# Four fused GNN layers: scores from two row groups, split products in the GIN layer, a layer norm without its scale, and a new step order

## The diff under test

- Scores: queries and keys of even heads are laid in rows 0 to 31, those of odd heads in rows 32 to 63 (3 parts x 8 heads = 24 rows, and 3 rows of ones). The four matmuls of a pair of heads read 32 rows each, in turn from the two row groups, and are issued together once both maxima of the two heads before are taken.
- GIN: the product with the Gram matrix and the four with W1 are each three fp32r products of high and low halves in place of one fp32 product. ScalarE makes the high half of z, GpSimd the low one.
- Layer 1: the first of its two norms only centres and clamps at 0; the second one's guard becomes 1e-5 times the variance plus 1e-10, by one small operation. A scale (Ln, Exp) and a pass over 512 columns go.
- Fewer, wider operations: `proj_evac` takes het and gate in one 256-wide add, `h3_bias` and `residual_bias` one operation each for four. `features_low` moves from VectorE to GpSimd and reads SBUF.
- Order: the second half of layer 1 (`mix1`, `hop1` and what follows) goes from the end of step t to the start of step t+1, with much else reordered on every engine; `keep_warm` counts are new.

```diff
             def proj_evac(t, r):
...
-                dve.tensor_copy(het[:, r, :], ps_e[:, D:2 * D])
-                dve.tensor_tensor(gate[:, r, :], ps_e[:, 2 * D:3 * D], bt_rows[:, :], ALU.add)\
+                dve.tensor_tensor(het_gate[:, r, :], ps_e[:, D:3 * D], bt_rows[:, :], ALU.add)\
                     .then_inc(e_proj.semaphore, 1)
...
-            def normed_x0(t, p):
-                apply(t, 2, h1_e, X[p], mv_e, rs_e, e_rs, e_xn)
-            def relu1(t):
-                dve.wait_ge(e_xn.semaphore, e_xn.at(t, 2))
-                dve.tensor_scalar(h1_e[:, :, :], h1_e[:, :, :], 0.0, None, ALU.max).then_inc(e_h1.semaphore, 1)
+            def centred_x0(t, p):
+                dve.wait_ge(e_mv.semaphore, e_mv.at(t, 2))
+                for r in range(R):
+                    last = dve.tensor_scalar(h1_e[:, r, :], X[p][:, r, :], mv_x[:, r, 0:1], 0.0, ALU.subtract, ALU.max)
+                last.then_inc(e_h1.semaphore, 1)
             def stats_h1(t):
                 dve.wait_ge(e_h1.semaphore, e_h1.at(t))
-                stats_e(t, 3, h1_e)
+                stats_e(t, 3, h1_e, mv_e)
+                dve.wait_ge(e_mv.semaphore, e_mv.at(t, 3))
+                dve.scalar_tensor_tensor(out=mv_e[:, :, 1], in0=mv_x[:, :, 1], scalar=1e-5, in1=mv_e[:, :, 1],
+                                         op0=ALU.mult, op1=ALU.add).then_inc(e_mv.semaphore, 1)
...
             def h3_bias(t, q):
...
-                for r in range(R):
-                    last = dve.scalar_tensor_tensor(out=ZH[q][:, r, :], in0=xn_l[:, r, :], scalar=0.0,
-                                                    in1=bfin_rows[:, :], op0=ALU.max, op1=ALU.add)
-                last.then_inc(l_zh.semaphore, 1)
-            def features_low(t):
-                dve.wait_ge(l_ht.semaphore, l_ht.at(t))
-                dve.scalar_tensor_tensor(out=ht_low[:, :], in0=ps_l[0][:, :], scalar=0.0,
-                                         in1=ht_high[:, :].bitcast(fp32), op0=ALU.max, op1=ALU.subtract)\
-                    .then_inc(l_low.semaphore, 1)
+                dve.scalar_tensor_tensor(out=ZH[q][:, :, :], in0=xn_l[:, :, :], scalar=0.0,
+                                         in1=bfin_rows[:, :].unsqueeze(1).to_broadcast([P, R, D]),
+                                         op0=ALU.max, op1=ALU.add).then_inc(l_zh.semaphore, 1)
...
+            def features_low(t):
+                pool.wait_ge(l_ht.semaphore, l_ht.at(t))
+                pool.tensor_tensor(ht_low[:, :], ht_l[:, :], ht_high[:, :].bitcast(fp32), ALU.subtract)\
+                    .then_inc(l_low.semaphore, 1)
+            def z_low(t):
+                pool.wait_ge(l_zt.semaphore, l_zt.at(t))
+                pool.tensor_tensor(zt_low[:, :], zt[:, :], zt_high[:, :].bitcast(fp32), ALU.subtract)\
+                    .then_inc(l_zlow.semaphore, 1)
...
             def zt_evac(t):
                 act.wait_ge(l_z_ps.semaphore, l_z_ps.at(t))
+                act.activation(zt_high[:, :], ps_l[1][:, :], ACT.Copy)
                 act.activation(zt[:, :], ps_l[1][:, :], ACT.Copy).then_inc(l_zt.semaphore, 1)
...
+            def split_product(dst, high, low):
+                mm(dst, high, zt_high[:, :], stop=False)
+                mm(dst, low, zt_high[:, :], start=False, stop=False)
+                return mm(dst, high, zt_low[:, :], start=False)
             def quadratic(t):
-                pe.wait_ge(l_zt.semaphore, l_zt.at(t))
-                mm(ps_l[0][:, :], gram[:, :], zt[:, :]).then_inc(l_kz_ps.semaphore, 1)
+                pe.wait_ge(l_zlow.semaphore, l_zlow.at(t))
+                split_product(ps_l[0][:, :], gram_high[:, :], gram_low[:, :]).then_inc(l_kz_ps.semaphore, 1)
...
             def hidden(t, b):
...
-                mm(ps_l[b % 2][:, :], w1_sb[:, b * P:(b + 1) * P], zt[:, :]).then_inc(l_hid_ps.semaphore, 1)
+                cols = slice(b * P, (b + 1) * P)
+                split_product(ps_l[b % 2][:, :], w1_high[:, cols], w1_low[:, cols]).then_inc(l_hid_ps.semaphore, 1)
...
-            def scores(pair, u, j, q):
-                g, h = u // GPG, 2 * (u % GPG) + j
-                if u == 0 and j == 0:
+            def scores(pair, u, q):
+                g, k = divmod(u, GPG)
+                if u == 0:
                     pe.wait_ge(l_rows.semaphore, l_rows.at(pair))
-                if due(h_max.at(pair, 2 * u + j - 1)):
-                    pe.wait_ge(h_max.semaphore, h_max.at(pair, 2 * u + j - 1))
+                if due(h_max.at(pair, 2 * u)):
+                    pe.wait_ge(h_max.semaphore, h_max.at(pair, 2 * u))
                 for i in range(HALVES):
-                    last = mm(ps_s[j][:, i * N:(i + 1) * N], qk_cols[q][:, g * N + i * P:g * N + (i + 1) * P],
-                              key_rows[q][:, h, g * N:(g + 1) * N])
-                last.then_inc(h_qk.semaphore, 1)
+                    for j in range(2):
+                        rows = slice(GROUP * j, GROUP * (j + 1))
+                        last = mm(ps_s[j][:, i * N:(i + 1) * N], qk_cols[q][rows, g * N + i * P:g * N + (i + 1) * P],
+                                  key_rows[q][rows, k, g * N:(g + 1) * N])
+                last.then_inc(h_qk.semaphore, 2)
...
             def body(t, p, known):        # TensorE
                 early, late, heads, tail = (mine(known, back) for back in range(4))
                 if tail:
-                    scores(t - 3, 6, 0, 1 - p)
-                    scores(t - 3, 6, 1, 1 - p)
+                    head_transpose(t - 3, 1, 0)
+                if late:
+                    mix1(t - 1, 0)
+                if tail:
+                    head_transpose(t - 3, 1, 1)
+                    scores(t - 3, 5, 1 - p)
+                    attend(t - 3, 0, 1, 1 - p)
+                if late:
+                    mix1(t - 1, 1)
+                if tail:
+                    attend(t - 3, 1, 0, 1 - p)
+                    head_transpose(t - 3, 2, 0)
+                if late:
+                    hop1(t - 1, 1 - p)
+                if tail:
                     attend(t - 3, 1, 1, 1 - p)
+                    head_transpose(t - 3, 2, 1)
...
```

More of the change, by code:

```diff
@@ L55, in four_layer_gnn_kernel @@
     QROWS = 96
+    GROUP = 32
+    ROWS = 3 * HEADS
     SLOPE = 0.01
@@ L88, in four_layer_gnn_kernel @@
         rmsw_row = sb("rmsw_row", [1, HID])
-        gram = sb("gram", [P, D])
+        gram_high = sb("gram_high", [P, D], fp32r)
+        gram_low = sb("gram_low", [P, D], fp32r)
+        w1_high = sb("w1_high", [P, HID], fp32r)
+        w1_low = sb("w1_low", [P, HID], fp32r)
         gram_lin = sb("gram_lin", [P, 1])
@@ L122, in four_layer_gnn_kernel @@
         qk_cols = [sb(f"qk_cols{i}", [QROWS, 2 * N], bf16) for i in range(2)]
-        key_rows = [sb(f"key_rows{i}", [QROWS, HEADS, 2 * N], bf16) for i in range(2)]
+        key_rows = [sb(f"key_rows{i}", [2 * GROUP, HEADS // 2, 2 * N], bf16) for i in range(2)]
         st_e = sb("st_e", [P, R, 6])
         mv_e = sb("mv_e", [P, R, 2])
+        mv_x = sb("mv_x", [P, R, 2])
         lv_e = sb("lv_e", [P, R])
@@ L155, in four_layer_gnn_kernel @@
         zt = sb("zt", [P, R * P])
+        zt_high = sb("zt_high", [P, R * P], fp32r)
+        zt_low = sb("zt_low", [P, R * P], fp32r)
         hid = sb("hid", [P, HB, R * P])
@@ L210, in four_layer_gnn_kernel @@
         p_w1t = sem("p_w1t")
+        p_even = sem("p_even")
+        p_pick = sem("p_pick")
+        p_scaled = sem("p_scaled")
+        p_halves = sem("p_halves")
         adj_in = [sem(f"adj_in{i}") for i in range(2)]
@@ L400, in residual_bias @@
                     pool.wait_ge(l_x2.semaphore, l_x2.at(tl - 1))
[L401 to L404, removed]
+                pool.tensor_tensor(x_b2[:, :, :], X[q][:, :, :], b2_rows[:, :].unsqueeze(1).to_broadcast([P, R, D]), ALU.add)\
+                    .then_inc(l_xb.semaphore, 1)
             carried = [0]
@@ L479, in body @@
                 early, late, heads, tail = (mine(known, back) for back in range(4))
+                if heads:
+                    residual_bias(t - 2, p)
                 if tail:
+                    normalise(t - 3, 3)
                     normalise(t - 3, 4)
+                if late:
+                    residual1(t - 1, 1 - p)
+                if heads:
+                    features_low(t - 2)
+                if late:
+                    diagonal(t - 1, 1 - p)
+                if tail:
                     normalise(t - 3, 5)
-                if late:
-                    mask(t - 1, 1 - p)
-                if tail:
                     normalise(t - 3, 6)
@@ L493, in body @@
                 if late:
-                    residual_bias(t - 1, 1 - p)
+                    z_low(t - 1)
+                if tail:
+                    normalise(t - 3, 7)
+                    final_out(t - 3, 0, 1 - p)
                 if heads:
                     normalise(t - 2, 0)
-                if tail:
-                    final_out(t - 3, 0, 1 - p)
-                if heads:
                     normalise(t - 2, 1)
```

(182 more changed lines are left out.)

342 lines of the change are left out of this document (155 added, 187 removed).

## The program it belongs to

```python
def reference(x, adj, ...):
    h = relu(LN(x)); x = x + L0(h, adj)     # gated high/low-pass, ELU
    h = relu(LN(x)); x = x + L1(h, adj)     # LN again with gamma/beta, normalised Laplacian, softplus
    h = relu(LN(x)); x = x + L2(h, adj)     # GIN: agg = eps*h + adj@h; silu(rms(agg@W1+b1)*w)@W2+b2, hidden width 512
    h = relu(LN(x)); x = x + L3(h, adj)     # 8-head attention, below
def L3(feats, adj_mat, ...):
    feat_proj = (feats @ fc_w + fc_b)        # 8 heads of 128
    logits = q + k.T                         # q = feat_proj @ q_w + q_b, k = feat_proj @ k_w + k_b, per head
    masked = leaky_relu(logits + (1 - adj_mat) * -1e9, 0.01)
    out = softmax(masked) @ feat_proj
    return sigmoid(out @ fp_w + fp_b + feats)
```

## Where the time went without the edit

| what | value |
|---|---|
| time, median of 3 | 973.0 us (972.39 to 973.01) |
| profiled execution, its own time / span | 972.47 us / 970.7 us |
| busy over the span | PE 96%, DVE 88%, ACT 84%, POOL 66% |
| busy in a stretch of 50 us with four pairs live (450 to 500 us) | PE 49.17, DVE 47.86, ACT 45.89, POOL 35.54 us |
| chain that ended last | DVE 48%, PE 33%, issue 10%, ACT 4%, POOL 3% |
| score matmul, 96 rows x 256 columns bf16, 512 of them | 273 ns each, from start to modelled end |
| granted TensorE clock over the span | 0.99 |

### Its profile

The page is one execution under the profiler, slowest core; times in us unless marked ns, Lnnn a source line. Parts: engine busy times, 40 slices in busy tenths (PEclk is TensorE's granted clock), DMA queues, the critical chain, the costliest instruction groups (busy, mean ns, idle before and its releaser), DMA issues.

```text
span 970.7 us, 21141 instructions
## 1 busy us (share of the span) xinstructions
PE 932.3 (96%) x6556; PEld 794.5 (82%) x6556; DVE 859.0 (88%) x3554; ACT 812.1 (84%) x2289; POOL 636.0 (66%) x968
## 2 busy tenths in 40 slices
PE   6999999999999999999999999999999999999897
PEld 5887778888888878888888878887888878888786
DVE  4656799999999999999999999999999999988673
ACT  2444578898989899898989899898989899888796
POOL 0124266777677676777677676777677676785654
PEclk9799999999999999999999999999999999999999
DMA  4101010010101010000101010000001010000000
GB/s 113 33 1 33 2 34 3 18 28 19 28 13 34 2 46 2 17 29 19 29 13 33 3 45 2 18 28 19 29 12 35 2 45 2 7 7 8 6 13 11
DMA packets 31853, 20.43 MB, mean 21 GB/s; under 512 B 4346, under 2 KB 31485, under 8 KB 31742
## 3 DMA queue, kind: packets, MB, share of 16 engines
q1 hardware_dynamic: 29310, 17.39, 6.3%
q10 hardware_dynamic: 2432, 1.71, 0.6%
HBM read 14.50 MB, written 4.19 MB: 19 GB/s over the span
## 4 chain that ended last, share of the span: by engine, by line
DVE 48%; PE 33%; issue 10%; ACT 4%; POOL 3%; DMA 0%; SPq 0%; POOLq 0%; DVEq 0%; ACTq 0%
PE ps_e L1343 11%; PE ps_l L1343 10%; DVE S L1155 9%; DVE S L1167 8%; DVE hid L1085 4%; PE ps_o L1574 4%; DVE st_e L922 4%; DVE xn_e L933 3%; PE ps_t L1559 3%; DVE mix L972 2%; DVE h_e L933 2%; DVE mv_e L927 2%; DVE y_e L1034 1%; DVE nm L1165 1%; PE ps_l L1511 1%
## 5 line engine op out<-in xcount | busy, mean ns | idle before, releaser
L466 POOL TENSOR_SCALAR S<-S,rc 128x256 f32<-128x256 f32 x512 | 308.2, 619 | 0.0
L1574 PEld LDWEIGHTS ps_o<-G,ET 128*128 128x128 f32 x2048 | 250.3, 192 | 21.0 <-issue 13.4
L1574 PE MATMUL ps_o<-G,ET 128*128 128x128 f32 x2048 | 262.8, 275 | 0.7 <-ACT ET L675 0.5
L665 ACT ACTIVATE S<-S,nm 128x256 f32<-128x256 f32 x512 | 254.1, 500 | 2.0 <-DVE S L1167 1.9
L1155 DVE CUSTOM_DVE_ANT_0 S<-ps_s,M 128x256 f32<-128x256 f32 x512 | 185.8, 417 | 0.2 <-issue 0.2
L675 ACT ACTIVATE ET<-ps_t 128x512 f32<-128x512 f32 x256 | 149.6, 586 | 21.3 <-PE ps_o L1574 11.6
L1167 DVE SCALAR_TENSOR_TENSOR S<-S 128x1024 f32<-128x1024 f32 x128 | 161.9, 1266 | 0.0
L1559 PE MATMUL ps_t<-ident,S 128*128 128x128 f32 x1024 | 148.8, 273 | 4.4 <-ACT ET L675 3.7
L463 POOL TENSOR_TENSOR fence_pool<-fence_pool 128x1 f32<-128x1 f32 x128 | 40.7, 318 | 166.5 <-DVE rc L1172 165.2
L1559 PEld LDWEIGHTS ps_t<-ident,S 128*128 128x128 f32 x1024 | 119.9, 141 | 31.5 <-issue 25.6
L445 POOL TENSOR_TENSOR hid<-hid,sq 128x512 f32<-128x512 f32 x64 | 88.3, 1410 | 29.6 <-ACT sq L635 29.6
(11 more groups left out here) (173 smaller groups left out, 1950.7 us busy)
## 6 DMA issues: line engine op xcount, KB each, us to landing
A<-in_adj_dram SPq DMA_DIRECT2D x16, 512.0 KB, 4.0
x_in<-in_x_dram SPq DMA_DIRECT2D x16, 256.0 KB, 2.8
out_dram<-res SPq DMA_DIRECT2D x32, 128.0 KB, 1.8
key_rows<-qk_cols SPq DMA_DIRECT2D x48, 8.0 KB
hid<-in_L_gnn_fc_w_dram ACTq DMA_DIRECT2D x1, 512.0 KB, 6.2
sq<-in_L_gnn_fp_w_dram ACTq DMA_DIRECT2D x1, 512.0 KB, 7.4
w_sb<-in_L_gnn_W_dram ACTq DMA_DIRECT2D x2, 256.0 KB, 8.3
xn_l<-in_L_gnn_W_self_dram ACTq DMA_DIRECT2D x1, 64.0 KB, 2.5
```

Source lines behind the costliest of these rows:

```text
L466: last = pool.tensor_scalar(row, row, rc[u % SB][:, k:k + 1], 1.0, ALU.mult, ALU.mult)
L665: ins = act.activation(row, row, ACT.Exp, bias=nm[u % SB][:, k:k + 1], scale=-1.0, accum_out=sm[u % SB][:, k:k + 1])
L1574: last = pe.matmul(ps_o[:, (HALVES * g + i) * D:(HALVES * g + i + 1) * D], ET[j][:, m, i * P:(i + 1) * P], G[q][:, HALVES * g + m, h, :], ...
```

## On the chip

Run time went up by 1.9%.

| | before | after |
|---|---|---|
| time, median | 972.69 us | 991.55 us (988.98 to 993.63) |
| ratio after / before | | 1.0193, 95% interval 1.0162 to 1.0223 |
| span of the profiled execution | 970.7 us | 991.8 us |
| one step of the pipeline, four pairs live | 54.66 us | 55.60 us |

A forecast was written before the change was run, and what follows sets the result against it. VectorE, with the largest share of the chain of waits, was counted first: 1.5 of 1.7 us saved per step, reordering neutral, 16 steps give 24 us, so 949 us, range 932 to 967 us.

The forecast's parts named there:

- I take the reordering as neutral.: Whole kernel: the new order of steps was taken to cost or gain nothing, 0 us in the sum.
- VectorE's work as a sum of durations: Each step with four pairs live: operations leaving VectorE, added up by their durations, were to save 1.7 us.
- The terms of the sum: VectorE, each step: features_low 0.69 us, layer 1's clamp 0.43, proj_evac 0.6, h3_bias perhaps 0.2, offset by the guard operation.
- het and gate: proj_evac: eight operations of 0.28 us become four of about 0.41 us, 0.6 us less per step.
- 1.5 us of 1.7 per step.: Share coming through: 1.5 of VectorE's 1.7 us saved per step, over 16 steps 24 us.
- The scores from two row groups: TensorE, each step: if they overlap, 32 matmuls of roughly 0.11 us give back up to 1.7 us.
- The rival: Steps bound by handovers; new order, later scores and z's low half add 0.7 us each: 984 us; slower had 0.11.

## Looking back

### Why the prediction was wrong

The main cause of the measured outcome is the new order of the work, on the compute engines and in the DMA queue. With the edits that shed work alone, in the old order and with the old queue, the kernel took 966.0 us, 6.1 us less than before. The same edits in the new order, with the load of x put back to its early place (and in both kernels the GIN products in fp32 and the features' low half on VectorE), took 983.4 us: 17.4 us for the compute engines' order and the fillers, of which 12.0 lie in the steps and 4.8 at the start and the end of the profiled spans. In these two kernels VectorE does the same operations, but in the new order they keep it busy for 53.2 us a step, in the old for 51.8; its idle time fell from 2.6 to 1.9 us, and the step grew from 54.4 to 55.1. The late load takes another 9.4 us (982.2 us with it early, 991.6 us with it late; 8.3 us by the ratios to the kernel before, as the two were timed in different series). The split GIN products and the subtractions on GpSimd give 1.2 us back, within the noise. These four differences lead from the kernel before to the one after, one behind the other, so that their sum of 19.5 us is no check of them; it is not 18.9 only because the kernel before took 972.1 us in one series and 972.7 in the other.

**"I take the reordering as neutral."** This is the step that failed. It was an assumption without a row behind it, about the largest part of the diff; it was wrong by 17.4 us with the load early and by 27 with it late. The queue at least could have been priced. The SyncE list puts the load of x behind two stores, and each store waits for GpSimd's output sum. In the trace before, that sum ends at 468.2 us and the statistics of x start at 474.3 us: 6 us of room for a load of 2.8 us behind 512 KB of adj. In the changed kernel the sum ends at 476.5 us and VectorE comes to the statistics at 480.8 us, so it stood 1.06 us a step, of which 0.54 came back with the load early again. The late load alone, in the kernel before, cost 0.7 us; it took the new order to make it a loss.

**VectorE's work as a sum of durations.** The forecast took 1.7 us a step off VectorE. In the changed kernel its busy time a step rose, from 52.5 to 53.0 us, because some of its operations waited out GpSimd's: nm, 128x4 on the row maxima, took 322 ns in place of 198 on average; h_e, the centring of layer 1, 496 ns where it took 284 with the same edits in the old order; degc, 128x4 on the degrees, 764 in place of 174. Per step that is 1.0, 0.85 and 0.6 us. Against it the pass on S, 128x1024, became shorter by 0.4 us a step and elu by 0.2. That such a stretch is made by the coincidence, and not by the operation, three runs show. Moving GpSimd's mask made nm short and ZH long, 1.39 us for 0.68, with no gain (985.3 us against 982.2); moving degc out of GpSimd's way as well made it 157 ns again and the kernel 6.3 us faster, from 985.3 to 979.0 us, with other operations shifted by the same move; and in the old order all three are short. Which operation pays is no fixed matter: with both subtractions off GpSimd, in the new order, nm and h_e took 193 and 343 ns, the pass on S 1355 in place of 1218, and the kernel was no faster (983.4 us against 982.2). The Trainium skill, "SBUF — State Buffer", section "Who interferes with whom", says that VectorE's instructions with two SBUF inputs or in a two-port mode and GpSimd's share a pair of ports that is locked for a whole instruction, so that the second to come waits for the first to finish. By that rule the trace agrees in the main: degc and nm start while a GpSimd operation runs and end 0.03 and 0.02 us behind it. An operation of 0.16 us that started only then would end later than that, so the hold is not shown to the nanosecond, and spans on GpSimd are rough. The page speaks of who waits; that a 128x4 operation of 0.15 us takes up to 1.00 us by it is this trace's.

**The terms of the sum.** They were too large also where nothing collides. In the old order VectorE shed 0.6 to 0.7 us a step and not the 1.0 us that the same edits stood for. The widest miss is het and gate: the forecast took two operations of 0.28 us against one of 0.41, 0.15 us each time. But neighbours overlap, and start to start is what counts. In the kernel before, VectorE's timeline has (start us, us)

```profile
437.30 0.28 DVE L965 COPY het<-ps_e 128x128 f32<-128x128 f32 x1
437.50 0.28 DVE L966 TENSOR_TENSOR gate<-ps_e,bt_rows 128x128 f32<-128x128 f32 x1
437.69 0.89 DVE L1111 SCALAR_TENSOR_TENSOR ZH<-xn_l,bfin_rows 128x128 f32<-128x128 f32 x4
```

so the two take 0.39 us, and the wide one, by the same measure in the old order, 0.33 us. The saving is 0.06 us each, 0.24 us a step where 0.6 was written.

**"1.5 us of 1.7 per step."** The share that comes through was taken as nearly all. The edits alone shed 0.6 us of VectorE's work a step and the step fell by 0.2 us. The scores from two row groups did overlap, as forecast: four of them in a row take 0.39 us from start to modelled end where they took 0.60, so 1.7 us for the 32 of a step, which is the most that was written. The 512 of the kernel kept TensorE busy for 82.9 us before and 50.2 us after. But its whole busy time fell by only 9.3 us with the edits alone (932.3 to 923.0). The chain of waits changes between TensorE and VectorE several times in a step, and a saving counts only in the stretch where its engine is the one that is waited for: with the edits alone the chain went from 48% VectorE and 33% TensorE to 31% and 56%.

**The rival.** The strongest way to the other side was named as handovers in the new order, with 984 us, and as its carriers the later scores and z's low half. The outcome was on that side, 991.6 us. The carriers were others: VectorE's wait for the joined scores is 0.5 us a step, as before, and taking z's low half away, together with the features' one, changed nothing that can be measured.

**What stays open.** With the load early, and mask and degc moved, the kernel is at 979.0 us against 966.0 for the edits alone in the old order. Of the 11.9 us between their profiled spans about 4 lie outside the steps (2 us at the start, 2 at the end), where new fillers and new order were not tried apart. The other 8 us are 0.4 us in each step with four pairs live, and more in the first and the last steps. h_e, at 489 ns for 284, is still stretched there, but how much of the rest is such stretches and how much is waits was not separated, nor was it tried which part of the order (VectorE's, GpSimd's, ScalarE's or TensorE's list) makes the loss.

### What to carry to other kernels

A new order is a change like any other and has to be priced: for each queue ask what now stands ahead of a transfer, and for each pair of engines that get in each other's way ask which operations now run at the same time. Here two engines were each busy for over 95% of a step, and of 0.6 us taken off one of them 0.2 came through. A saving by merging operations is read from start to start, not from durations. Try the edits in the old order first; here they gained 6 us, and the order with the late load lost 27.

### What the runs showed of the hardware that was not expected

A tiny VectorE operation can be as dear as a wide one: 128x4 elements took 0.15 us alone and 1.00 us when they met a GpSimd pass over 1024 columns. It goes both ways: GpSimd's four normalising operations take 1.83 to 1.87 us in most places and 2.90 us where VectorE's 128x1024 operation starts just ahead of them. And the same load of 256 KB landed in 2.8 us when issued alone, in 4.4 us behind the load of adj in the changed kernel, and in 4.9 to 5.5 us when it was put behind it in the kernel before.
